# An MLP over pairs of sequences, its up projections as seven block products

**Profile.** One profiled execution on the slowest core, in us unless ns is written; L12 is line 12 of the kernel. 1 busy time (PEld: TensorE's weight loads), 2 busy tenths in 40 slices (PEclk: granted clock), 3 DMA queues, 4 the chain that ended last, 5 costly groups with the idle time before them and its releaser, 6 DMA issues.

```text
span 1268.1 us, 15822 instructions
## 1 busy us (share of the span) xinstructions
PE 1242.5 (98%) x5600; PEld 1027.7 (81%) x5600; DVE 539.6 (43%) x715; ACT 554.7 (44%) x767; POOL 208.9 (16%) x167
## 2 busy tenths in 40 slices
PE   7999999999999999999999999999999999999987
PEld 5888888888888888888888888888888888788776
DVE  5344434335322333422233342223334222678986
ACT  5344344444333444433345443324543333466666
POOL 1322222000000200000020000002000000678871
PEclk9999999999999999999999999999999999999999
DMA  5764442332322222322222322222232220756534
GB/s 184 273 215 168 173 150 89 110 104 90 122 100 83 83 97 106 117 88 91 80 95 89 122 99 99 99 74 85 98 132 99 91 88 19 233 181 204 180 135 165
DMA packets 49889, 155.67 MB, mean 123 GB/s; under 512 B 6324, under 2 KB 6324, under 8 KB 48838
## 3 DMA queue, kind: packets, MB, share of 16 engines
q1 hardware_dynamic: 49862, 155.33, 36.1%
HBM read 132.23 MB, written 23.08 MB: 122 GB/s over the span
## 4 chain that ended last, share of the span: by engine, by line
PE 85%; POOL 8%; DMA 2%; ACT 1%; issue 1%; DVE 1%; SPq 1%; POOLq 0%; DVEq 0%; ACTq 0%
PE psum L412 84%; POOL res L1105 3%; POOL res L1107 3%; DMA wu<-wdu_split 1%; ACT z L782 1%; POOL sm L1098 1%; DMA wk_raw<-wts_dram 1%; DVE sm L1009 1%; PE psum L451 1%; PE psum L636 0%; DVE z L1003 0%; SPq L280 0%; ACT yf L806 0%; POOL sm L1096 0%; DVE h_hl L983 0%
## 5 line engine op out<-in xcount | busy, mean ns | idle before, releaser
L931 DVE TENSOR_TENSOR w_hl<-raw,w_hl 128x1536 fp32r<-128x1536 f32 (+1 forms) x116 | 176.2, 1519 | 474.2 <-ACT w_hl L747 474.2
L412 PE MATMUL psum<-g_hl,w_hl 128*128 128x512 f32 x1536 | 367.7, 389 | 0.0
L412 PE MATMUL psum<-a_all,w_hl 128*128 x1536 | 367.6, 389 | 0.0
L747 ACT CAST w_hl<-raw 128x1024 fp32r<-128x1024 f32 (+1 forms) x128 | 161.6, 1266 | 432.8 <-PE psum L412 432.0
L412 PEld LDWEIGHTS psum<-g_hl,w_hl 128*128 128x128 f32 x1536 | 288.3, 188 | 59.9
L412 PEld LDWEIGHTS psum<-a_all,w_hl 128*128 128x128 f32 x1536 | 288.3, 188 | 59.8
L412 PE MATMUL psum<-cms,w_hl 128*128 128x512 f32 x768 | 183.2, 389 | 0.0
L412 PEld LDWEIGHTS psum<-cms,w_hl 128*128 128x128 f32 x768 | 144.2, 188 | 29.9
L1081 POOL TENSOR_TENSOR w_hl<-raw,w_hl 128x1024 fp32r<-128x1024 f32 x12 | 28.5, 2408 | 661.3 <-ACT w_hl L747 661.3
L926 DVE TENSOR_TENSOR g_hl<-gf,g_hl 128x512 fp32r<-128x512 f32 x128 | 88.1, 689 | 64.9 <-ACT g_hl L740 64.1
L738 ACT ACTIVATE gf<-psum,sm 128x512 f32<-128x512 f32 x128 | 87.5, 684 | 50.6 <-PE psum L412 50.4
(11 more groups left out here) (86 smaller groups left out, 924.4 us busy)
## 6 DMA issues: line engine op xcount, KB each, us to landing
raw<-mlp_dram SPq DMA_DIRECT2D x64, 768.0 KB, 4.3
raw<-mlp_dram SPq DMA_DIRECT2D x64, 512.0 KB, 3.2
wdu_split<-prep SPq DMA_DIRECT2D x36, 512.0 KB, 2.9
wd<-wdu_split SPq DMA_DIRECT2D x12, 1024.0 KB, 7.4
wu<-wdu_split SPq DMA_DIRECT2D x12, 1024.0 KB, 5.5
prep<-wdu_dram SPq DMA_DIRECT2D x36, 256.0 KB, 3.1
res<-x_dram SPq DMA_DIRECT2D x4, 1024.0 KB, 7.0
bc<-gb_dram SPq DMA_DIRECT2D x8, 256.0 KB, 3.6
```

Source lines behind the costliest of these rows:

```text
L412: ins = nc.tensor.matmul(ps, lw(el), rw(er), start=first and i == 0, stop=last and i == 2)
L747: nc.scalar.copy(w_hl[s][:, 0, 0:width], raw[s][:, 0:width]).then_inc(w_hi_done, 1)
L931: nc.vector.tensor_tensor(w_hl[s][:, 1, 0:width], raw[s][:, 0:width], f(w_hl[s][:, 0, 0:width]), ALU.subtract).then_inc(w_lo_done, 1)
```

**Old kernel.**

| what | before |
|---|---|
| median of three executions | 1,272.42 us (1,272.31 to 1,274.12) |
| profiled execution: span, first to last instruction | 1,268.1 us |
| TensorE (PE) busy | 1,242.5 us, 98% |
| weight loads (PEld) | 1,027.7 us, 81% |
| VectorE (DVE) busy | 539.6 us, 43% |
| ScalarE (ACT) busy | 554.7 us, 44% |
| GpSimd (POOL) busy | 208.9 us, 16% |
| mean granted TensorE clock | 0.998 of full speed |

**Computes.**

```python
# x: (4, 512, 512); V = 512, H = 2048; all float32
attn_out = softmax((x @ Wq) @ (x @ Wk).T * V ** -0.5) @ (x @ Wv) @ Wp + bp
cms = gelu(attn_out @ cW1 + cb1) @ cW2 + cb2 + one_hot(codes)      # layer one: 512 -> 2048 -> 512
mod = gelu(concat([attn_out, cms], -1) @ mW1 + mb1) @ mW2 + mb2    # layer two: 1024 -> 2048 -> 512
y = clip(x + cms + mod, 0, 1)
# three times: y = norm(y + gelu(y @ Wd[e] + bd[e]) @ Wu[e] + bu[e]) * gamma[e] + beta[e], e by sequence
```

**Patch.** The MLP handles two sequences at a time. The up projection is cut into 2x2 blocks: two halves of the input features, two halves of the hidden features, and the two sequences as the columns. A *quad* is one tile of each hidden half for both sequences. It is formed by seven block products (Strassen's scheme in Winograd's form) in place of eight: P1, P6, P7, P5, P2, P4, P3. Each has two blocks of 128 input features, three matmuls each, so 6 matmuls in layer one and 12 in layer two. Their weight operands are sums of weight blocks, made by GpSimd and split by ScalarE and VectorE in pieces of 256 columns, five ahead, in a ring of six. VectorE puts the products together (`combine_*`). The input operands (seven for each pair, 1,024 columns on 128 partitions, high and low) are made of sums of the attention output: those of the first pair in the third round of the attention, those of the second pair in the first chunk; these are stored to DRAM and loaded back for the second pair. In layer two the attention halves of the first four products come first, then the halves on `cms`, whose operands are made at that turn.

A *chunk* is two quads and then their down products (8 steps of 12 matmuls); the down banks are added to SBUF by VectorE at the end of each chunk. There are 16 chunks, eight for each pair. Splits of `weight_lo` and the input operands are the "splits" of 256 and of 1,024 columns. The first pair's result is stored to DRAM in the meantime and loaded back; at the end of the MLP the second pair's adds and clips stand in VectorE's program inside the first step of the expert layers. The loops over sequences are written out.

```diff
+PAIRS = B // 2
+QL = HT // 2
+QC = 2
+NCHUNK = 2 * QL // QC
+NCH = PAIRS * NCHUNK
+PROD = 7
+P1, P6, P7, P5, P2, P4, P3 = range(PROD)
+BANK_OF = (0, 1, 2, 3, 0, 2, 3)
+LAYER_STEPS = (tuple((i, 0) for i in range(PROD)),
+               tuple((i, e) for e in range(2) for i in range(4)) + tuple((i, e) for i in range(4, PROD) for e in range(2)))
...
+AHEAD = 5
+RING = 6
+NRAW = 3
+DSTEP = 8
+GHL = 3
...
+                if ci == NCHUNK - 1:
+                    sp.wait_ge(s_astore, 16 * PROD)
+                    sp.wait_ge(aop_used, AOP)
+                    for i in range(PROD):
+                        sp.dma_start(f(a_ops[:, i, :, :, :]), aop_dram[i]).then_inc(s_aload[i], 16)
+                    sp.dma_start(xs[0][:, :, :, :], xin[0:2].rearrange("b p k n -> p b k n")).then_inc(s_xs[0], 16)
...
+            def up_bank_free(ci, q, prod, part):
+                Q = QC * ci + q
+                if part:
+                    return
+                if prod <= P5 and ci == 0:
+                    pe.wait_ge(dve_done, J_PV3 + prod + 1 if q else J_PV3)
+                elif prod <= P5:
+                    pe.wait_ge(d_evac, 8 * (ci - 1) + 4 * q + prod + 1)
+                elif prod == P2:
+                    pe.wait_ge(u_done, Q + 1)
+                elif prod == P4:
+                    pe.wait_ge(comb, 5 * Q + 2)
+                else:
+                    pe.wait_ge(comb, 5 * Q + 3)
+            def up_rows_ready(ci, q, prod, part):
+                p, l, c = chunk_of(ci)
+                if c or q:
+                    return
+                if part:
+                    pe.wait_ge(op_lo[2 + p], prod + 1)
+                elif l == 0 and p == 0:
+                    pe.wait_ge(op_lo[0], PROD)
+                elif l == 0:
+                    pe.wait_ge(s_aload[prod], 16)
+            def up_quad(ci, q):
+                l = chunk_of(ci)[1]
+                for pos, (prod, part) in enumerate(LAYER_STEPS[l]):
+                    n = aop_at(ci, q) + pos
+                    up_bank_free(ci, q, prod, part)
+                    up_rows_ready(ci, q, prod, part)
+                    pe.wait_ge(aop_lo, n + 1)
+                    ops = c_ops if part else a_ops
+                    for kk in range(2):
+                        ins = mm3(bank[4 * q + BANK_OF[prod]],
+                                  lambda e: ring[n % RING][:, e, kk * P:(kk + 1) * P],
+                                  lambda e: ops[:, prod, e, kk, :],
+                                  prod <= P5 and part == 0 and kk == 0, part == l and kk == 1, skip=prod > P5)
+                    ins.then_inc(aop_used, 1)
+            def down_bank_free(ci, q, m):
+                Q = QC * ci + q
+                if m == 0:
+                    pe.wait_ge(gelu_done, 4 * Q + C11 + 1)
+                else:
+                    pe.wait_ge(comb, 5 * Q + (0, 1, 4, 5)[m])
+            def down_chunk(ci):
+                for d in range(DSTEP):
+                    k, q = divmod(d, 2)
+                    if q == 0:
+                        pe.wait_ge(w_lo_done, 4 * ci + k + 1)
+                    pe.wait_ge(g_lo_done, DSTEP * ci + d + 1)
+                    for m in range(DT):
+                        if k == 0:
+                            down_bank_free(ci, q, m)
+                        mm3(bank[4 * q + m], lambda e: w_hl[k % 2][:, e, m * P:(m + 1) * P],
+                            lambda e: g_hl[(DSTEP * ci + d) % GHL][:, e, :], k == 0, k == 3).then_inc(d_used, 1)
+            for ci in range(NCH):
+                for q in range(QC):
+                    up_quad(ci, q)
+                down_chunk(ci)
...
+            def weight_hi(n):
+                ci, q, prod, part = aop_place(n)
+                piece = piece_at(ci, q) + part
+                if prod in (P1, P2, P4):
+                    act.wait_ge(s_raw[piece % NRAW], 16 * (piece // NRAW + 1))
+                else:
+                    act.wait_ge(sums_done, 4 * piece + {P5: 1, P6: 2, P7: 3, P3: 4}[prod])
+                if n >= RING:
+                    act.wait_ge(aop_used, n - RING + 1)
+                nc.scalar.copy(ring[n % RING][:, 0, :], aop_src(n)).then_inc(aop_hi, 1)
...
+            def copy_first(ci, q):
+                Q = QC * ci + q
+                act.wait_ge(aop_used, used_after(ci, q, P1))
+                if Q:
+                    act.wait_ge(comb, 5 * (Q - 1) + 1)
+                nc.scalar.copy(u_t[:, :], bank[4 * q + BANK_OF[P1]]).then_inc(u_done, 1)
...
+            def layer_hi(p, i):
+                if i == 0:
+                    act.wait_ge(d_evac, 8 * (p * NCHUNK + 3) + 2)
+                    if p == 0:
+                        act.wait_ge(s_astore, 16 * PROD)
+                    else:
+                        act.wait_ge(y0_done, 2)
+                if i in (P6, P7, P5, P4):
+                    act.wait_ge(t_sum[2 + p], {P5: 1, P6: 2, P7: 3, P4: 4}[i])
+                if i == P4:
+                    act.wait_ge(op_lo[2 + p], P7 + 1)
+                src = (src_pair(1, 0, 0), g[:, 1, 2:4, :], c_t3[:, :, :], g[:, 1, 0:2, :],
+                       src_pair(1, 1, 0), c_t4[:, :, :], src_pair(1, 1, 1))[i]
+                nc.scalar.copy(c_ops[:, i, 0, :, :], src).then_inc(op_hi[2 + p], 1)
...
+            def attention_sum(s, i):
+                b11, b12, b21, b22 = (src_pair(s, y, n) for y in range(2) for n in range(2))
+                if i == P7:
+                    dve.wait_ge(dve_done, (PER + JPV + DT, J_PV3 + DT)[s])
+                    nc.vector.tensor_tensor((a_t3, c_t3)[s][:, :, :], b22, b12, ALU.subtract).then_inc(t_sum[s], 1)
+                if i == P5:
+                    nc.vector.tensor_tensor(b12, b12, b11, ALU.subtract).then_inc(t_sum[s], 1)
+                if i == P6:
+                    dve.wait_ge(t_sum[s], 2)
+                    nc.vector.tensor_tensor(b11, b22, b12, ALU.subtract).then_inc(t_sum[s], 1)
+                if i == P4:
+                    dve.wait_ge(t_sum[s], 3)
+                    nc.vector.tensor_tensor((a_t4, c_t4)[s][:, :, :], b21, b11, ALU.subtract).then_inc(t_sum[s], 1)
...
+                def first_pair_rows(m):
+                    if b == 2 and m < 3:
+                        attention_lo(0, (P1, P3, P2)[m])
+                    elif b == 2:
+                        attention_sum(0, P7)
+                        attention_sum(0, P5)
                 lo_jobs(n + JV, LOW, v_n, tiles=(0, 1, 2))
-                lo_jobs(n + JPT, HIGH, pT)
+                lo_jobs(n + JPT, HIGH, pT, after=first_pair_rows)
                 lo_jobs(n + JV + DT, LOW, v_n, tiles=(3,))
+                if b == 2:
+                    attention_lo(0, P7)
+                    attention_lo(0, P5)
                 x_lo_parts(b + 1)
-                attn_lo(n + JPV, b)
+                if b == 2:
+                    attention_sum(0, P6)
+                    attention_lo(0, P6)
+                    attention_sum(0, P4)
+                    attention_lo(0, P4)
...
+            def weight_lo(n):
+                dve.wait_ge(aop_hi, n + 1)
+                nc.vector.tensor_tensor(ring[n % RING][:, 1, :], aop_src(n), f(ring[n % RING][:, 0, :]), ALU.subtract).then_inc(aop_lo, 1)
+            def combine_v(ci, q):
+                Q = QC * ci + q
+                dve.wait_ge(u_done, Q + 1)
+                dve.wait_ge(aop_used, used_after(ci, q, P6))
+                nc.vector.tensor_tensor(v_t[:, :], bank[4 * q + BANK_OF[P6]], u_t[:, :], ALU.add).then_inc(comb, 1)
+            def combine_w(ci, q):
+                Q = QC * ci + q
+                dve.wait_ge(comb, 5 * Q + 1)
+                dve.wait_ge(aop_used, used_after(ci, q, P7))
+                nc.vector.tensor_tensor(w_t[:, :], bank[4 * q + BANK_OF[P7]], v_t[:, :], ALU.add).then_inc(comb, 1)
+            def combine_22(ci, q):
+                Q = QC * ci + q
+                dve.wait_ge(comb, 5 * Q + 2)
+                dve.wait_ge(aop_used, used_after(ci, q, P5))
+                nc.vector.tensor_tensor(g[:, q, 3, :], bank[4 * q + BANK_OF[P5]], w_t[:, :], ALU.add).then_inc(comb, 1)
...
+            def down_add(ci, seq):
+                p, l, c = chunk_of(ci)
+                for m in range(DT):
+                    dst = res[:, 2 + seq, m, :]
+                    dve.wait_ge(d_used, 4 * DSTEP * ci + 24 + 4 * seq + m + 1)
...
+                        nc.vector.tensor_tensor(dst, bank[4 * seq + m], dst, ALU.add).then_inc(d_evac, 1)
...
+            def layer_sum(p, i):
+                b11, b12, b21, b22 = (src_pair(1, y, n) for y in range(2) for n in range(2))
+                t1, t2 = g[:, 1, 0:2, :], g[:, 1, 2:4, :]
+                if i == P5:
+                    dve.wait_ge(d_evac, 8 * (p * NCHUNK + 4))
+                    nc.vector.tensor_tensor(t1, b12, b11, ALU.subtract).then_inc(t_sum[2 + p], 1)
...
+            for n in range(AHEAD):
+                weight_lo(n)
+            attention_rows(J_PV3, HIGH, B - 1)
+            for ci in range(NCH):
+                p, l, c = chunk_of(ci)
```

(153 more changed lines are left out.)

535 lines of the change are left out of this document (282 added, 253 removed).

**Forecast.** TensorE, busy for all of the 100 us from 300 to 400, was taken to bound the kernel where the change acts. A 65 us gain less 26 us of losses left net 39 us: 1,233 us predicted, range 1,216 to 1,252.

**After the run.** New time over old: 0.9779, so faster.

The changed kernel takes 1244.25 us (median of four, 1242.86 to 1244.74) against 1272.98 us for the kernel before in the same comparison: ratio 0.9779, 95% interval 0.9765 to 0.9793, or 29 us less. The forecast was 39 us less. TensorE (PE) has 5,312 matmuls in place of 5,600 and is busy 1193.2 us; VectorE (DVE) rose from 539.6 to 786.3 us, GpSimd (POOL) from 208.9 to 346.1, ScalarE (ACT) hardly (558.5).

The account below looks back on a forecast made before the run.

Parts of the forecast that it names:

- 288 fewer matmuls: Up products of the MLP: seven block products for eight leave 2,016 of 2,304 matmuls, worth 65 us, all on TensorE's path.
- The second pair's operands: Chunk 0: forming these operands there, a place without cover, was to cost 2 us.
- the small allowance: Each chunk: 0.3 us, 5 us in all, for products, copies and combinations waiting on one another.
- The third attention round: Forming the first pair's operands there puts 1.2 us pieces between the splits that TensorE awaits: 5 us lost.
- The turns to layer two: At each turn, four sums and seven 1.2 us splits stand against 5.4 us of attention-half products: 3 us each, 6.
- The second pair's start: Reloading seven 1 MB operands at 282 GB/s takes 26 us, beside 21.7 us of down products: 3 us lost.
- 0.3 us a chunk, 5 us in all: VectorE's work fits a first-layer chunk on average, but the second quad has about 9.8 us beside 9.5 us of matmuls.
- The expert layers: At the end, adds and clips stand ahead of the residual work on VectorE, already full there: 5 us lost.
- The rival by which the in-order chain of ScalarE, VectorE and TensorE fails to keep up: MLP: each of 32 quads loses 2.5 us, 80 us in all, ending at 1,287 us; chance of slower 0.05.

**Why the prediction was right in direction and too high in gain.**

A chunk is two quads of up products and their down products: 180 matmuls or 40.8 us in layer one, 264 or 59.84 us in layer two. What a stage "lost" is its time beyond that, or beyond the same stage in the kernel before.

**What made the kernel faster: 288 fewer matmuls, shown.** The forecast took 65 us for the seven products in place of eight, all on the path of TensorE. The MLP runs at 0.2267 us a matmul before and after (the forecast's 0.2257 came from a count of 443 in 100 us, with those at both edges), so the gross gain was 65.3 us. With the 288 matmuls put back, by computing products twice, and all else as changed the kernel took 1295.7 us against 1244.25: they are worth 51.5 us in this kernel. That is less than 65.3 us because the extra matmuls filled 13.4 us of waits. The rest of the change, without that saving, costs 23 us against the kernel before (1295.7 against 1272.5).

**What was lost: 26 us forecast, 39.5 us measured, term by term.**

- *The second pair's operands: 2 us forecast for chunk 0.* This is the step that failed. Chunk 0, in which they are made, lost 3.9 us, and chunk 1, for which only the small allowance stood, 7.0. The forecast priced the making of the operands and their reload, and not their store: seven transfers of 1 MB stood in the DMA queue ahead of a 256 KB load of down weights, which took 14 us in place of 2.8, and TensorE stood for 4.35 us and then ran at half clock (0.50 granted from 288 to 292 us). With the stores issued one and two chunks later the kernel took 1237.6 us in place of 1244.25, and chunk 1 fell from 47.8 to 41.6 us. The Trainium skill, "DMA: Bandwidth & Descriptors", section "Queues, rings and completion order", says that within one ring the descriptors are consumed in order; the late load behind the stores agrees with it.
- *The third attention round: 5 us forecast, 7.1 lost.* The mechanism was right, 1.22 us pieces between the splits that TensorE awaits: it waited 0.65 and 4.18 us. The size was off by what came behind: the granted clock was 0.57 in the next 4 us. But the place of the pieces was not the whole cause: with all of them behind those splits the kernel took 1242.85 us, and a wait of 4.86 us stood ahead of the scores instead. With GpSimd making their low parts it took 1245.7 us. How the loss divides between the amount of work and the waiting of VectorE and ScalarE on each other stays open.
- *The turns to layer two: 6 us forecast, 8.3 lost.* It was argued that four attention halves (5.4 us) cover part of the work. With each half in the order of its product the kernel took 1245.2 us, 1.0 more, and the turns 2.7 us more in all. So the larger part of the loss stays in either order: TensorE waits for the line of sums, copies and splits for the `cms` operands on VectorE and ScalarE, or for what stands behind it (1.34 us for ScalarE's copy of the first product, 1.38 us for a combination on VectorE). No run shortened that line itself.
- *The second pair's start: 3 us forecast for the reload of its operands, 4.2 lost, by another cause.* No wait on that reload is in the trace: the seven loads moved at about 420 GB/s, where the forecast took 282, and fitted beside the down products. In chunk 8 TensorE waits three times, 0.7 to 1.5 us each, for combinations on VectorE; an add of 2.56 us and a clip of 1.21 us for the first pair's result stand ahead of two of them. This was read from the trace; no run moved the add or the clip.
- *0.3 us a chunk, 5 us in all; 4.1 lost.* It came as 0.82 us in five layer-one chunks and as nothing in six layer-two chunks. The forecast had it that VectorE is late in the second quad (its estimate of 26.5 us of work a chunk met 26.4 measured). It missed why: with GpSimd's sums of weight blocks reduced to one column the kernel took 1236.9 us, these chunks lost nothing, and chunks 0 and 8 lost 2 us less each. VectorE's subtractions are longer while GpSimd works beside it. The Trainium skill, "SBUF — State Buffer", section "SBUF: two separate sides", says that a VectorE operation with two SBUF inputs and a GpSimd operation that reads SBUF exclude one another on a shared port pair; the trace agrees, with 1.22 against 0.68 us for such an operation and 0.68 in both cases for one with an input in PSUM.
- *The expert layers: 5 us forecast, 4.1 lost.* The adds and clips stand on VectorE from 1067 to 1075 us ahead of the splits of the first unit, and TensorE waits 4.3 us, where it waited 1.9 in the kernel before; the granted clock was 0.50 in the 4 us after the wait. This was read from the trace and not tested.
- *The start, 0.8 us,* stood in no term and is within scatter: in the eight profiled executions of kernels with the change the third product of probabilities and v starts between 157.8 and 160.2 us, against 158.2 in the kernel before.

The rival by which the in-order chain of ScalarE, VectorE and TensorE fails to keep up and each of 32 quads loses 2.5 us did not come: the chunks away from the turns and the first two lose 0.8 us or nothing.

**What to carry to other kernels.**

When matmuls are cut by adding and subtracting operands, take the saved matmuls from the row of one, and then look for the places where a block of new work stands ahead of something small that is due soon: an in-order engine's queue and a DMA queue alike. Price the stores of a spill as well as its reload, and issue them where the next due load is far. Work given to GpSimd is not free for VectorE when both read SBUF.

**What the runs showed of the hardware that was not expected.**

VectorE's subtraction of 512 columns from SBUF took 0.68 us alone and 1.22 us beside GpSimd; with GpSimd working on operands of 1,024 columns beside it, a sum of 1.22 us took 3.37.

The longest stalls of TensorE cost more than themselves. Stretches of 4 us of the changed kernel around the stall of 4.35 us behind the stores (the granted clock is the number ahead of the DMA share), and behind two stalls of 1.3 and 1.4 us at the first turn:

```profile
284.00:288.00 4.00, 0.23 (x1) 0.24 (x2) 1.58 (x4) 2.23 (x5) 0.23 (x1) 0.75 0.79 317
288.00:292.00 4.00, 4.00 (x10) 3.13 (x11) 3.82 (x6) 2.15 (x5) 3.69 (x4) 0.50 0.22 69
292.00:296.00 4.00, 4.00 (x17) 3.23 (x17) 2.82 (x6) 1.54 (x3) 0.00 (x0) 0.90 0.18 66
...
416.00:420.00 4.00, 4.00 (x19) 3.28 (x18) 2.83 (x6) 2.62 (x6) 3.84 (x5) 1.00 0.62 244
```

The clock stood at 0.50 of full speed, the lower of its two levels (1.2 GHz), with 10 matmuls in 4 us in place of 19, after TensorE had stood nearly idle; behind the two short stalls it stayed at 1.00. The same came in the third attention round (0.57 from 166 to 170 us, behind a wait of 4.18 us) and in the expert layers (0.50 from 1079 to 1083 us, behind one of 4.28 us). The length of the stall alone does not tell: behind a wait of 3.54 us the clock stayed at 1.00 (ahead of the scores of the third attention round, in a kernel with the operands and the expert-weight copies in another order), and behind one of 2.35 us at the end of the kernel before it fell to 0.57. The Trainium skill, "TensorE: Matmul & The Clock Gate", section "What's actually happening", describes a gate with just these two levels that closes when the engine idles; the trace agrees.
